# Paged attention on one core: own keys of four kv heads turned, spread under a mask and multiplied as one product

**Trace summary.** One profiled execution on the slowest core, in us unless ns is written; L12 is line 12 of the kernel. 1 busy time (PEld: TensorE's weight loads), 2 busy tenths in 40 slices (PEclk: granted clock), 3 DMA queues, 4 the chain that ended last, 5 costly groups with the idle time before them and its releaser, 6 DMA issues. The chain is left out here.

```text
span 1595.9 us, 32670 instructions
## 1 busy us (share of the span) xinstructions
PE 1507.0 (94%) x8848; PEld 1216.3 (76%) x8848; DVE 869.4 (54%) x2263; ACT 860.1 (54%) x2593; POOL 719.3 (45%) x938
## 2 busy tenths in 40 slices
PE   7999999999999999999999999998879988998789
PEld 5788888778888888888888888886668854555486
DVE  4678887744545545555445555554910036777536
ACT  3689989845555555555555555554232225556412
POOL 2377676734445445445445445442566621112011
PEclk9999999989999999999999999999989998999899
DMA  7534343447667667667667667671111140000341
GB/s 204 171 108 134 109 134 109 141 144 226 200 200 224 205 191 225 208 197 225 204 195 220 206 195 220 207 207 46 37 46 46 46 179 3 0 0 0 106 152 53
DMA packets 239288, 228.38 MB, mean 143 GB/s; under 512 B 28208, under 2 KB 200400, under 8 KB 237456
## 3 DMA queue, kind: packets, MB, share of 16 engines
q1 hardware_dynamic: 209168, 134.69, 29.1%
q0 software_dynamic: 30080, 93.21, 18.9%
HBM read 200.45 MB, written 27.34 MB: 143 GB/s over the span
## 5 line engine op out<-in xcount | busy, mean ns | idle before, releaser
L801 DVE CUSTOM_DVE_ANT_0 wk<-psum,wk 128x544 f32<-128x544 f32 x256 | 185.5, 725 | 357.8 <-PE psum L738 356.9
L829 ACT ACTIVATE wk<-psum 128x512 f32<-128x512 f32 x256 | 152.9, 597 | 348.7 <-PE psum L745 344.7
L235 POOL DMA_INDIRECT gathered_values<-in_v,idx_now x256 | 263.9, 1031 | 111.1 <-issue 59.6
L754 PE MATMUL psum<-wk,gathered_values 128*128 128x128 f32 x2048 | 270.8, 275 | 2.2 <-ACT wk L830 1.7
L754 PEld LDWEIGHTS psum<-wk,gathered_values 128*128 128x128 f32 x2048 | 248.8, 192 | 6.0 <-ACT wk L830 2.2
L405 POOL TENSOR_SCALAR roped<-raw,wk 128x128 f32<-128x128 f32 x320 | 181.8, 584 | 118.2 <-DVE raw L579 116.6
L737 PE MATMUL psum<-gathered_keys,qb 128*128 128x288 f32 x512 | 193.8, 460 | 8.2 <-DMA gathered_keys<-in_kT 5.4
L823 ACT ACTIVATE wk<-wk,small 128x544 f32<-128x544 f32 x256 | 187.5, 732 | 3.4 <-DVE small L805 3.4
L611 PE MATMUL psum<-w_high,x_high 128*128 128x512 f32 x384 | 158.5, 413 | 11.2 <-DVE w_low L526 11.2
L744 PE MATMUL psum<-ident,wk 128*128 128x128 f32 x1024 | 153.8, 273 | 0.1
L738 PE MATMUL psum<-gathered_keys,qb 128*128 128x256 f32 x512 | 153.6, 382 | 0.0
(11 more groups left out here) (252 smaller groups left out, 2706.1 us busy)
## 6 DMA issues: line engine op xcount, KB each, us to landing
gathered_keys<-in_kT SPq DMA_DIRECT2D x1024, 64.0 KB
q_dram<-stage_q SPq DMA_DIRECT2D x64, 256.0 KB, 2.3
qb<-q_dram POOLq DMA_DIRECT2D x32, 512.0 KB
gathered_values<-in_w SPq DMA_DIRECT2D x11, 1024.0 KB, 5.4
wo_raw<-in_wo SPq DMA_DIRECT2D x32, 256.0 KB, 2.6
big<-lag_dram SPq DMA_DIRECT2D x32, 256.0 KB, 5.4
v_dram<-stage_v SPq DMA_DIRECT2D x16, 256.0 KB, 3.9
k_dram<-stage_q SPq DMA_DIRECT2D x16, 256.0 KB, 2.3
```

What stands on the lines that cost most here:

```text
L235: pool.indirect_dma_start(out=m.vg[:, half, k, :, :].rearrange("p h d -> p (h d)"), out_offset=None, in_=t["v"].rearrange("a g k n -> (a g ...
L754: nc.tensor.matmul(bank(m, 6 + j % 2)[:, 0:P], vg[:, slot, k, h, :], probs_t[:, j % 2, k * P:(k + 1) * P], start=(k == 0), stop=False)
L801: nc.vector.tensor_tensor_reduce(out=masked[:, j % 2, :], in0=scores_bank(j), in1=mask[:, j // HK, :], scale=1.0, scalar=-3.0e38, op0=ALU. ...
L829: nc.scalar.activation(probs_t[:, j % 2, 0:L], bank(m, 4), ACT.Copy)
```

**Starting point.**

- median of 3 runs: 1604.59 us
- span of the profiled execution: 1595.9 us
- PE busy in it: 1507.0 us (94%)
- weight loads busy: 1216.3 us (76%)
- VectorE, ScalarE, GpSimd busy: 869.4 (54%), 860.1 (54%), 719.3 us (45%)
- 700 to 900 us (attention): PE, VectorE, ScalarE, GpSimd busy: 198.25, 102.14, 109.27, 95.61 us
- the same stretch: granted clock, DMA share, GB/s: 1.00, 0.71, 208

**Computes.**

```python
kc = k_cache[block_table].reshape(bsz, L, HK, D)      # L = 512 cached keys
vc = v_cache[block_table].reshape(bsz, L, HK, D)
k_all = jnp.concatenate([kc, k], axis=1)              # and the sequence's own 32
v_all = jnp.concatenate([vc, v], axis=1)
valid_c = jnp.arange(L)[None, :] < cache_seqlens[:, None]
valid = jnp.concatenate([valid_c, jnp.ones((bsz, seqlen), dtype=bool)], axis=1)
k_all = jnp.repeat(k_all, rep, axis=2)                # rep = 4 query heads for a kv head
v_all = jnp.repeat(v_all, rep, axis=2)
scores = jnp.einsum('bqhd,bkhd->bhqk', q, k_all) * SCALE
scores = jnp.where(valid[:, None, None, :], scores, -1e+30)
probs = jax.nn.softmax(scores, axis=-1)
o = jnp.einsum('bhqk,bkhd->bqhd', probs, v_all)
```

**Patch.** The own keys' probabilities are scaled into a tile that collects four units (128 rows x 4 x 32 columns). Once in four units TensorE turns this tile (128x128), VectorE spreads the result over 4 x 128 columns and multiplies it with a mask, so that block h keeps only rows 32h to 32h+31, and TensorE multiplies it with the own values of the four heads, which now lie below one another in 128 partitions, as one product of 512 columns. The outputs of four units share one PSUM bank and are stored by one ScalarE instruction. v is written to DRAM by four DMAs a tile instead of one, in pieces of 512 bytes.

```diff
-        m.v_dram = scratch("v_dram", [2, TOK, HALF * D])
+        m.v_dram = scratch("v_dram", [2, B, HALF, S, D])
...
+def value_block(m, half, k):
+    return m.vg[:, half, k * HALF * D:(k + 1) * HALF * D]
+
+
+def own_value_block(m, half):
+
+    return m.vg[:, half, KT * HALF * D:KT * HALF * D + D]
...
 def load_own_values(pool, m, n, half):
-    pool.dma_start(m.vg[0:S, half, KT, :, :].rearrange("p h d -> p (h d)"),
-                   m.v_dram[half, bass.ds(n * S, S), :]).then_inc(m.v_in[half], 16)
+    pool.dma_start(own_value_block(m, half),
+                   m.v_dram[half, bass.ds(n, 1), :, :, :].rearrange("o h s d -> (o h s) d")).then_inc(m.v_in[half], 16)
...
-                sp.dma_start(m.v_dram[u // TILES, (u % TILES) * P:(u % TILES + 1) * P, :], stage_v[:, u % RING, :]).then_inc(v_out[u % RING], 16)
+                for b in range(BPT):
+                    sp.dma_start(m.v_dram[u // TILES, (u % TILES) * BPT + b, :, :, :].rearrange("h s d -> s h d"),
+                                 stage_v[b * S:(b + 1) * S, u % RING, :].rearrange("s (h d) -> s h d", h=HALF)).then_inc(v_out[u % RING], 16)
...
-                    pool.wait_ge(summed, (2 * n + half) * HALF - HALF + LEAD)
+                    pool.wait_ge(group_summed, 2 * n + half - 1 + LEAD)
...
                 for k in range(KT):
-                    nc.tensor.transpose(bank(m, 4)[:, k * P:(k + 1) * P], probs[:, j % 4, k * P:(k + 1) * P], m.ident)
-                nc.tensor.transpose(bank(m, 5)[0:S, 0:P], probs[:, j % 4, L:LA], m.ident).then_inc(p_turned, 1)
+                    ins = nc.tensor.transpose(turned_bank()[:, k * P:(k + 1) * P], probs[:, j % 4, k * P:(k + 1) * P], m.ident)
+                ins.then_inc(p_turned, 1)
+
+            def turn_own(g, i):
+                pe.wait_ge(own_spread, g + LEAD)
+                nc.tensor.transpose(own_bank(), own[:, i % 2, :], m.ident).then_inc(own_turned, 1)
...
-                if j % HALF == 0:
+                slot, r = (j // HALF) % 2, j % HALF
+                if r == 0:
                     pe.wait_ge(v_in[slot], (2 * it + j // HK) * V_DMAS + V_DMAS)
+                    pe.wait_ge(stored, GPI * it + j // HALF + 1 - 2 + LEAD)
                 pe.wait_ge(p_copied, u + 1 + LEAD)
-                pe.wait_ge(stored, u + 1 - 2 + LEAD)
                 for k in range(KT):
-                    nc.tensor.matmul(bank(m, 6 + j % 2)[:, 0:P], vg[:, slot, k, h, :], probs_t[:, j % 2, k * P:(k + 1) * P],
-                                     start=(k == 0), stop=False)
-                nc.tensor.matmul(bank(m, 6 + j % 2)[:, 0:P], vg[0:S, slot, KT, h, :], probs_t[0:S, j % 2, L:L + P],
-                                 start=False, stop=True).then_inc(summed, 1)
+                    ins = nc.tensor.matmul(out_bank(j // HALF)[:, r * P:(r + 1) * P], value_block(m, slot, k)[:, r * D:(r + 1) * D],
+                                           probs_t[:, j % 2, k * P:(k + 1) * P], start=(r == 0 and k == 0), stop=False, skip_group_check=True)
+                ins.then_inc(summed, 1)
+
+            def output_own(g, i):
+                pe.wait_ge(own_spread, g + 1 + LEAD)
+                nc.tensor.matmul(out_bank(i), own_value_block(m, i % 2), own_t[:, i % 2, :], start=False, stop=True,
+                                 skip_group_check=True).then_inc(group_summed, 1)
...
+                    if j % HALF == 1 and not (first and j < 5):
+                        turn_own(GPI * it + (j - 5) // HALF, (j - 5) // HALF % GPI)
                     if not (first and j < 3):
                         output(it if j >= 3 else it - 1, PER * it + j - 3, (j - 3) % PER)
+                    if j % HALF == 2 and not (first and j < 6):
+                        output_own(GPI * it + (j - 6) // HALF, (j - 6) // HALF % GPI)
...
-                nc.vector.tensor_scalar(probs[:, j % 4, :], probs[:, j % 4, :], inv_sum[:, j % 4:j % 4 + 1], None,
-                                        ALU.mult).then_inc(normed, 1)
+                scale = inv_sum[:, j % 4:j % 4 + 1]
+                nc.vector.tensor_scalar(own[:, (j // HALF) % 2, (j % HALF) * S:(j % HALF + 1) * S], probs[:, j % 4, L:LA], scale, None, ALU.mult)
+                nc.vector.tensor_scalar(probs[:, j % 4, 0:L], probs[:, j % 4, 0:L], scale, None, ALU.mult).then_inc(normed, 1)
+
+            def spread_own(g, i):
+                dve.wait_ge(own_turned, g + 1 + LEAD)
+                dve.wait_ge(group_summed, g + 1 - 2 + LEAD)
+                nc.vector.tensor_tensor(own_t[:, i % 2, :].rearrange("p (h n) -> p h n", h=HALF),
+                                        own_bank().unsqueeze(1).broadcast_to([P, HALF, P]),
+                                        own_rows.unsqueeze(2).broadcast_to([P, HALF, P]), ALU.mult).then_inc(own_spread, 1)
...
-                nc.scalar.activation(probs_t[:, j % 2, 0:L], bank(m, 4), ACT.Copy)
-                nc.scalar.activation(probs_t[0:S, j % 2, L:L + P], bank(m, 5)[0:S, 0:P], ACT.Copy).then_inc(p_copied, 1)
+                nc.scalar.activation(probs_t[:, j % 2, :], turned_bank(), ACT.Copy).then_inc(p_copied, 1)
```

More of the change, by code:

```diff
@@ L165, in build @@
         m.kg = gathered.enter_context(nc.sbuf_tensor("gathered_keys", [P, 2, NPP + 1, HALF, S], F32, side="right"))
-        m.vg = gathered.enter_context(nc.sbuf_tensor("gathered_values", [P, 2, KT + 1, HALF, D], F32, side="right"))
+        m.vg = gathered.enter_context(nc.sbuf_tensor("gathered_values", [P, 2, KT * HALF * D + D], F32, side="right"))
+        m.own_p = gathered.enter_context(nc.sbuf_tensor("own_probs_blocks", [P, 2, HALF * P], F32, side="right"))
         m.k_in = [m.sem("k_in0"), m.sem("k_in1")]
@@ L230, in gather_rows @@
     pool.wait_ge(m.rows_ready, hb + 1)
+def value_block(m, half, k):
+    return m.vg[:, half, k * HALF * D:(k + 1) * HALF * D]
+def own_value_block(m, half):
+    return m.vg[:, half, KT * HALF * D:KT * HALF * D + D]
 def gather_block(pool, t, m, half, k):
-    pool.indirect_dma_start(out=m.vg[:, half, k, :, :].rearrange("p h d -> p (h d)"), out_offset=None,
+    pool.indirect_dma_start(out=value_block(m, half, k), out_offset=None,
                             in_=t["v"].rearrange("a g k n -> (a g k) n"),
@@ L277, in project_all @@
     w_high, w_low = region("w1_high", [2, KT * 512]), region("w1_low", [2, KT * 512])
-    w_raw = m.vg[:, :, :, :, :].rearrange("p a b c d -> p (a b c d)")[:, 0:2 * KT * 512].rearrange("p (s n) -> p s n", s=2)
+    w_raw = m.vg[:, :, :].rearrange("p a n -> p (a n)")[:, 0:2 * KT * 512].rearrange("p (s n) -> p s n", s=2)
     x_raw = m.kg[:, :, :, :, :].rearrange("p a b c d -> p (a b c d)")[:, 0:TILES * DM].rearrange("p (t n) -> p t n", t=TILES)
@@ L330, in _ @@
                 sp.sem_inc(q_out[i], 16)
-                sp.sem_inc(v_out[i], 16)
+                sp.sem_inc(v_out[i], 16 * BPT)
             def load_weights(c, slot):
@@ L378, in _ @@
             for i in range(RING):
-                sp.wait_ge(v_out[i], 16 + 16 * VU // RING)
+                sp.wait_ge(v_out[i], 16 * BPT * (1 + VU // RING))
         @block.gpsimd
@@ L424, in _ @@
                     for done in v_out:
-                        pool.wait_ge(done, 16 + 16 * VU // RING)
+                        pool.wait_ge(done, 16 * BPT * (1 + VU // RING))
                     gather_rows(nc, pool, m, 0, 0, 0)
@@ L458, in _ @@
                 act.wait_ge(projected, u + 1 + LEAD)
-                act.wait_ge(v_out[u % RING], 16 * (u // RING) + 16)
+                act.wait_ge(v_out[u % RING], 16 * BPT * (u // RING + 1))
                 nc.scalar.activation(stage_v[:, u % RING, :], bank(m, u % RING), ACT.Copy).then_inc(released, 1)
@@ L649, in attend_pages @@
     sem = m.sem
-    kg, vg, k_in, v_in, q_in = m.kg, m.vg, m.k_in, m.v_in, m.q_in
+    kg, k_in, v_in, q_in = m.kg, m.k_in, m.v_in, m.q_in
     q_t = m.qb[:, :].rearrange("p (s h n) -> p s h n", s=2, h=HK)
@@ L653, in attend_pages @@
     mask, masked, probs = tiles[:, 0:2], tiles[:, 2:4], tiles[:, 4:8]
-    probs_t = m.wk[:, 8 * LA:].rearrange("p (s n) -> p s n", s=2)
+    probs_t = m.wk[:, 8 * LA:8 * LA + 2 * L].rearrange("p (s n) -> p s n", s=2)
+    own = m.wk[:, 8 * LA + 2 * L:8 * LA + 2 * L + 2 * P].rearrange("p (s n) -> p s n", s=2)
+    own_t = m.own_p
     out_t = m.big[:, :].rearrange("p (h n) -> p h n", h=HQ)
     row_max, bias, row_sum, inv_sum = (m.small[:, 128 + 4 * i:132 + 4 * i] for i in range(4))
+    own_rows = m.small[:, 144:144 + HALF]
     UNITS = B * HK
@@ L659, in attend_pages @@
     ITERS = UNITS // PER
+    GROUPS = UNITS // HALF
+    GPI = PER // HALF
     vector_order = sem("vector_order2")
@@ L670, in attend_pages @@
     summed = sem("summed")
+    own_turned = sem("own_turned")
+    own_spread = sem("own_spread")
+    group_summed = sem("group_summed")
     stored = sem("stored")
@@ L679, in scores_bank, with turned_bank, own_bank, out_bank @@
         return m.psum[:, o:o + LA]
+    def turned_bank():
+        return bank(m, 4)
+    def own_bank():
+        return bank(m, 5)[:, 0:P]
+    def out_bank(g):
```

(46 more changed lines are left out.)

**After the run.** New time over old: 1.0056, so slower.

| | before | after |
|---|---|---|
| median of 7 runs | 1604.59 us | 1613.51 us (1606.41 to 1618.19) |
| span of the profiled execution | 1595.9 us | 1604.7 us (its own time 1606.41 us) |
| PE busy | 1507.0 us (94%) | 1435.0 us (89%) |
| attention, first score product to the first product of the next stage | 776.5 us (324.1 to 1100.6) | 782.0 us (324.6 to 1106.6) |

The ratio of after to before is 1.0056, with a 95% interval of 1.0035 to 1.0078: slower by about half a per cent. Of the 8.8 us between the two profiled spans 5.5 are in the attention, 0.5 ahead of it and 2.8 behind it, where the program is the same.

What follows compares the result with a forecast made beforehand. The prediction took TensorE to bound the attention: 1604.6 us, less 67 saved there, plus 16 for late keys and 2 for the first stage's stores, gives 1556 us, range 1536 to 1586.

Steps and rivals of the forecast that it cites:

- What bounds the stage: In the attention of the 256 units, TensorE bounds the time, with VectorE and ScalarE about half busy.
- The saving: Attention: own turn and own value product go, 0.53 us a unit; four units save about 1.05 us, 64 groups about 67.
- The added work on VectorE and ScalarE, and the four stores a tile: Attention: VectorE gains 0.3 us a unit, ScalarE loses a copy, both keep slack; first-stage stores cost some 2 us.
- I take 0.5 us off for each of 32 sequences, 16 us: Attention: keys arrive late once units are shortened by a tenth, costing 0.5 us a sequence, 16 us in all.
- SyncE's part: Attention key loads: nine issues take 4.46 us, so sixteen need 8 us, with 16 register loads ahead in the first half.
- The landing "on top": Attention: the keys' landing comes on top of SyncE's issues; no size was given.
- The way named for a slower end: Key loads bound both halves, attention gains nothing, 48 further stores at 0.5 us delay q's projection: about 1612 us; slower 0.04.

**Why the prediction was wrong.**

The forecast was 1556 us (1536 to 1586), a gain of 3%; the changed kernel took 1613.5 us, half a per cent more than before. TensorE's work fell by more than forecast, but the keys of each sequence came too late, TensorE stood idle 81 us more, and its clock fell after some of the waits, which cost another 44 us.

**What bounds the stage: right for before, not after.** The prediction had TensorE's work bound the attention. It did set the pace in the kernel before; with the sixteen page loads of a half replaced by a single DMA that kernel gained only 9 us (1595.8 against 1604.9 us).

**The saving: right in kind, too small.** The prediction took 0.53 us a unit for the two removed instructions and gave back 1.06 us for four units, 67 us in all. The added ones cost 0.11 + 0.86 us a group, near the 1.06. But a group of four went from 11.88 to 9.97 us, which is 122 us in all. The value product over 32 partitions also delayed the instructions on both its sides, by 0.09 and 0.10 us; four times 0.53 + 0.19 less 0.97 is the 1.91 us that a group lost. With this product widened to 128 partitions in the kernel before and everything else kept, a unit took 2.58 instead of 2.97 us.

**The added work on VectorE and ScalarE, and the four stores a tile: harmless.** In the attention TensorE's weight loads waited 7.8 us for VectorE's scaling and its products 0.2 us, and the attention began at 324.6 us instead of 324.1, where 2 us had been allowed.

**The step that failed: "I take 0.5 us off for each of 32 sequences, 16 us".** The prediction named the late keys and put too low a price on them: TensorE waited 85.9 us for keys, 30 waits of 2.9 us on average, where it had waited 5.4 us before, so the term was 80 us and not 16. The main cause of the measured outcome is that: the pages of a half are called for one group of units ahead, the chain from that call to the arrival takes 14.5 us for the first half of a sequence, and the shortened group and what is left of its unit cover 11.3 us of it (723.2 to 734.5). With the sixteen page loads of a half replaced by a single DMA of as many bytes, always of the same pages, the changed kernel took 1477.8 us and had no such wait; its attention took 651.8 us instead of 782.0.

**Two parts make that chain, and the prediction counted one.** SyncE's part, 1.6 us of register loads and some 8.2 us of issues, was read off the trace. The landing "on top" got no number. It was 4.7 us, with the DMA engines full (share 0.92 to 1.03 from 728 to 743 us) of keys, values and queries. With the query loads alone cut from 512 to 64 KB the kernel took 1514.5 us, and the waits fell to 31.5 us; with the register loads alone moved ahead of the wait it took 1561.1 us, and they fell to 57.6 us. So each part alone accounts for some of the waiting; what the values add to it was not tried. The mean DMA share, 0.71 before and 0.69 after (700 to 900 us), hid the bursts. A sum would have been possible: before the change the cover was 13.7 us, and the few waits of up to 0.6 us said that the chain was about as long, so the 2.4 us by which the cover shrank, to 11.3 us, had to come back almost whole, once in a sequence: 74 us for 31 sequences, near the 80 measured.

**What no term of the sum held: the clock.** After a wait of 3.2 us the granted clock was 0.50 (1.2 of 2.4 GHz) from 737.7 to 743 us, and its mean from 700 to 900 us was 0.95 where it had been 1.00. With 2.1 us of products that nobody reads put into each wait the clock stayed at 1.00 and the changed kernel took 1576.9 us, 37 us less.

**The sum as measured**, for the attention, by TensorE's busy and idle time: 764.8 us busy and 11.7 idle before; 689.3 busy and 92.7 idle after; 644.9 busy and 6.9 idle in the changed kernel with the single key DMA, whose TensorE made the same products at full clock. So 776.5 us, less 119.9 of work, plus 44.4 by which the low clock stretched the rest, plus 81.0 of idle time, is the measured 782.0.

**The way named for a slower end.** The prediction gave 0.04 to 1612 us, for keys that hold the attention at its old pace and 48 further stores that delay the projection of q. The figure is near the 1613.5 us, in part by luck. By its own terms it would have been 1604.6 + 24 = 1628.6 us; the stores cost at most the 0.5 us by which the attention began later; and what kept the attention near its old time was one wait a sequence and a lower clock, not a key load that set the pace of every half.

**What to carry to other kernels.**

Before work is taken off the engine that sets the pace, write down for each transfer it waits on when it is called for, when it lands and how long the work between covers it; a wait of 0.6 us that shows up now and then says that the cover is used up, and what is saved beyond it can come back as waiting. Look at the DMA share in windows of a few microseconds, not over the stage. Then move what is free off the chain in the same change: here reading the page numbers ahead of the wait turned half a per cent lost into 2.9% won.

**What the runs showed of the hardware.**

- A float32 product over 32 partitions among products over 128 took 0.42 us, one over 128 of the same columns 0.22 us, and its weight load and the next one started with their products (725.08 and 725.50 us) and not 0.11 us ahead of them. Zero rows were cheaper than fewer rows: 1571.7 against 1604.9 us, one run, even with the keys late. The Trainium skill, TensorE: Matmul & The Clock Gate, section "Why this matters for your kernels", has a single product over 32 rows take the same time as one over 128. In this stream it took longer, and the measurement decides; what in the change of rows holds the weight load back is not shown here.
- Adding 65 us of useless products to TensorE made a kernel 37 us faster, since the clock after each wait stayed at 1.00. With waits of 1 us on average (the query loads cut to 64 KB) it stayed there by itself.
- Cutting a transfer of GpSimd's queue by 448 KB a sequence made keys of SyncE's queue come 2.4 us earlier after their call (12.1 against 14.5 us, one sequence of each trace).
- Page loads of 64 KB, one a page, went in packets of 0.46 KB on average; one DMA of sixteen such pages went in packets of 2 KB, with some 7% less of the DMA engines' time for a MB.
